# An attention block's depthwise convolution in six tap groups per half, with copied rows, and an attention matrix turned on VectorE

### What does this kernel compute?

```
h   = biasfree_layernorm(x)                        # over channels
x1  = gelu(depthwise_conv3x3(h[:, :16]))           # 16 channels
q,k,v,l = gelu(conv1x1(h[:, 16:]))                 # 8 channels each
att = softmax(avgpool(q) @ maxpool(k).T, axis=1)   # 8x8 for each image
out = concat(x1, l, att.T @ v) + x
m   = biasfree_layernorm(out)
hid = gelu(conv1x1(m));  hid += gelu(depthwise_conv3x3(hid))   # 128 channels
X   = out + conv1x1(hid)
y   = X + softmax(X Wq (X Wk).T, axis=1) (X Wv)    # over the 256 pixels of an image
```

### What was edited?

The nine taps become six groups. The centre tap and the two beside it stay single matmuls on `npad` (`ATTN_SINGLES`). For each column offset, the tap above and the tap below become one matmul (`ATTN_PAIRS`): a second buffer `npairs` holds the first 16 channels of each quadrant twice, once as they are and once two rows further up, so that 32 rows of weights hold the two taps. `npairs` lies in the memory of `prob`, which is written much later. SP fills it by 8 transfers for each half (16 partitions x 1190 elements, 4760 bytes a row), after the half's normalised input is there. Three memsets on POOL zero the border of `npad`, which the copies read.

The attention matrix is transposed by one `transpose` on DVE (32x32 blocks) and copied to `mix_w` from there; `turn` goes. The order on PE changes: two tap groups go ahead of `qk`, which is now called for each chunk; chunk 3 has its projection behind the first half's convolution. Several PSUM banks are renumbered.

```diff
+ATTN_SINGLES = (4, 3, 5)
+ATTN_PAIRS = ((0, 6), (1, 7), (2, 8))
+PAIR_RUN = 3 * IMAGE + SIDE * ROW
...
+            def place_pairs(H):
+                sp.wait_ge(normed[0], 4 * (H + 1))
+                at = G * H * IMAGE
+                for q in range(G):
+                    taken = npad[C * q:C * q + C2, :]
+                    sp.dma_start(npairs[C * q:C * q + C2, at:at + PAIR_RUN],
+                                 taken[:, at:at + PAIR_RUN]).then_inc(pairs_placed[H], 16)
+                    sp.dma_start(npairs[C * q + C2:C * (q + 1), at:at + PAIR_RUN],
+                                 taken[:, at + 2 * ROW:at + 2 * ROW + PAIR_RUN]).then_inc(pairs_placed[H], 16)
+
+            sp.wait_ge(npad_rows_zeroed, 3)
+            place_pairs(0)
+            place_pairs(1)
...
+            pool.memset(npad[:, 0:ROW], 0.0).then_inc(npad_rows_zeroed, 1)
+            pool.memset(between[:, :, 0:2 * ROW], 0.0).then_inc(npad_rows_zeroed, 1)
+            pool.memset(left, 0.0).then_inc(npad_rows_zeroed, 1)
...
+            def attn_singles(H, lo, hi, banks):
+                for i in range(lo, hi):
+                    tap = ATTN_SINGLES[i]
+                    for t in range(G):
+                        s = G * H + t
+                        for g in range(G):
+                            pe.matmul(inside(pixels(ps[quadrant(rotated(g, s)), banks[t], 0:NPIX]), tap),
+                                      c2("attn_taps")[quadrant(g), i * C:(i + 1) * C],
+                                      inside(padded(npad[quadrant(g), :], s, 1, tap), tap),
+                                      start=i == 0, stop=False)
+
+            def attn_pairs(H, lo, hi, banks, rows=range(G)):
+                pe.wait_ge(pairs_placed[H], 16 * 2 * G)
+                for i in range(lo, hi):
+                    above, below = ATTN_PAIRS[i]
+                    beside = (above + below) // 2
+                    for t in range(G):
+                        s = G * H + t
+                        for g in rows:
+                            last = pe.matmul(inside(pixels(ps[quadrant(rotated(g, s)), banks[t], 0:NPIX]), beside),
+                                             c2("attn_taps")[quadrant(g), (3 + i) * C:(4 + i) * C],
+                                             inside(padded(npairs[quadrant(g), :], s, 1, above), beside),
+                                             start=False, stop=i == 2)
...
-            attn_conv_taps(0, 0, 1, LOW)
+            attn_singles(0, 0, 2, LOW)
             pe.wait_ge(log_ready[0], 3)
             qk(0, 4)
-            attn_conv_taps(0, 1, 4, LOW)
+            qk(1, 4)
+            attn_singles(0, 2, 3, LOW)
             pool_queries(0, 5)
-            attn_conv_taps(0, 4, 6, LOW)
+            pe.wait_ge(log_ready[0], 4)
+            qk(2, 7)
             pe.wait_ge(kf_zeroed, 1)
-            pe.wait_ge(log_ready[0], 4)
-            channel_scores(0, (6, 7))
-            attn_conv_taps(0, 6, 9, LOW)
-            qk(1, 4)
-            turn(0, 5)
-            pe.wait_ge(attn_gelu, 2)
+            channel_scores(0, (5, 6))
+            attn_pairs(0, 0, 3, LOW)
+            qk(3, 7)
             mix(0, LOW)
-            pool_queries(1, 6)
+            pool_queries(1, 4)
...
-            channel_scores(1, (5, 7))
+            channel_scores(1, (5, 6))
...
-            attn_conv_taps(1, 0, 3, HIGH)
-            pe.wait_ge(log_ready[1], 1)
-            turn(1, 0)
-            attn_conv_taps(1, 3, 5, HIGH)
+            attn_singles(1, 0, 3, HIGH)
             pe.wait_ge(third_loaded, 16)
             pe.wait_ge(log_ready[1], 2)
-            pe.wait_ge(mix_ready, 2)
             fc1_all(0, LOW)
-            attn_conv_taps(1, 5, 7, HIGH)
+            attn_pairs(1, 0, 1, HIGH)
...
-            attn_conv_taps(1, 7, 8, HIGH, (2, 3))
+            attn_pairs(1, 1, 2, HIGH, (2, 3))
...
-            attn_conv_taps(1, 7, 8, HIGH, (0, 1))
-            attn_conv_taps(1, 8, 9, HIGH)
+            attn_pairs(1, 1, 2, HIGH, (0, 1))
+            attn_pairs(1, 2, 3, HIGH)
...
+                link(dve.tensor_tensor(att_blocks[:, H, :].rearrange("p (t c) -> p t c", t=G)[:, :, 0:C4], e,
+                                       att_inv[:, H, :].unsqueeze(2).to_broadcast([P, G, C4]), ALU.mult))
+                link(dve.transpose(att_turned[:, H, :], att_blocks[:, H, :]))
+                dve.tensor_copy(mix_w[:, G * H:G * (H + 1), C - C4:C],
+                                att_turned[:, H, :].rearrange("p (t c) -> p t c", t=G)[:, :, 0:C4]
                                 ).then_inc(mix_ready, 1)
```

More of the change, by code:

```diff
@@ L54 @@
 SECOND_COLS, SECOND_N = columns([
-    ("qk_w", QK), ("qk_keep", 1), ("qk_one", 1), ("attn_taps", 9 * C), ("attn_b", 1),
-    ("pool", CLASSES * P), ("ident", C4), ("keep", C),
+    ("qk_w", QK), ("qk_keep", 1), ("qk_one", 1), ("attn_taps", 6 * C), ("attn_b", 1),
+    ("pool", CLASSES * P), ("keep", C),
 ])
@@ L108, in build @@
         smax = sb("smax", [P, SLOTS, 2 * G])
+        npairs = prob[:, :, :].rearrange("p a n -> p (a n)")
         row_sum = sb("row_sum", [P, SLOTS, 2 * G])
@@ L175, in build @@
         unit_border_zeroed = sem("unit_border_zeroed")
+        npad_rows_zeroed = sem("npad_rows_zeroed")
+        pairs_placed = [sem(f"pairs_placed{H}") for H in range(HALVES)]
         centred, squared, var_ready, log_ready, rstd_ready, normed = (
@@ L229, in _ @@
             pool.memset(rows[:, :, 1:SIDE + 1, 0:1], 0.0).then_inc(unit_border_zeroed, 1)
+            between = npad[:, IMAGE - ROW:IMAGE - ROW + SLOTS * IMAGE].rearrange("p (i c) -> p i c", i=SLOTS)
+            pool.memset(npad[:, 0:ROW], 0.0).then_inc(npad_rows_zeroed, 1)
+            pool.memset(between[:, :, 0:2 * ROW], 0.0).then_inc(npad_rows_zeroed, 1)
+            left = npad[:, 0:SLOTS * IMAGE].rearrange("p (i y s) -> p i y s", i=SLOTS, s=ROW)[:, :, 1:SIDE + 1, 0:1]
+            pool.memset(left, 0.0).then_inc(npad_rows_zeroed, 1)
             pool.memset(kf[:, :, :], 0.0).then_inc(kf_zeroed, 1)
@@ L275, in variance, with qk @@
                 last.then_inc(var_ready[ln], 1)
[L277 to L285, removed]
+            def qk(k, bank):
+                pe.wait_ge(parity_split, CLASSES * (k + 1))
+                for cl in range(CLASSES):
+                    at = (k % 2 * CLASSES + cl) * QK
+                    last = pe.matmul(ps[:, bank, at:at + QK], parity[:, k, cl * P:(cl + 1) * P],
+                                     c2("qk_w"), start=True, stop=True)
                 last.then_inc(qk_proj, 1)
-            def attn_conv_taps(H, lo, hi, banks, rows=range(G)):
+            def attn_singles(H, lo, hi, banks):
                 for i in range(lo, hi):
-                    tap = TAP_ORDER[i]
+                    tap = ATTN_SINGLES[i]
[11 more added lines that the diff above has]
+                    beside = (above + below) // 2
                     for t in range(G):
@@ L294, in attn_conv_taps @@
                         for g in rows:
[L295 to L299, removed]
+                            last = pe.matmul(inside(pixels(ps[quadrant(rotated(g, s)), banks[t], 0:NPIX]), beside),
+                                             c2("attn_taps")[quadrant(g), (3 + i) * C:(4 + i) * C],
+                                             inside(padded(npairs[quadrant(g), :], s, 1, above), beside),
+                                             start=False, stop=i == 2)
+                if hi == 3:
                     last.then_inc(attn_conv, 1)
@@ L323, in channel_scores @@
                 last.then_inc(att_scores, 1)
[L325 to L333, removed]
             def mix(H, banks):
@@ L775, in _ @@
             attn_act(1, LOW)
-            qk_act(1, 4)
+            qk_act(1, 7)
             act.preload_act_table_set(exp_tables)
-            scale_queries(1, 6)
+            scale_queries(1, 4)
             square(1, 0, LOW)
@@ L988, in _ @@
             pool_keys(0)
-            softmax_in(0, (6, 7))
+            softmax_in(0, (5, 6))
             dve.wait_ge(blocks_zeroed, 1)
+            dve.wait_ge(mix_preset, 1)
             softmax_out(0)
-            dve.wait_ge(mix_preset, 1)
-            mix_weights(0, 5)
             pool_keys(1)
@@ L1120 @@
     ball = arr(L0_conv_qkvl_b).reshape(4, C4)
-    attn_taps = np.zeros((C, 9, C), f)
-    attn_taps[np.arange(C2), :, C2 + np.arange(C2)] = dw
-    attn_taps[C2:, CENTRE, 0:C4] = wall[2].T
-    attn_taps[C2:, CENTRE, C4:C2] = wall[3].T
+    attn_taps = np.zeros((C, 6, C), f)
+    for i, tap in enumerate(ATTN_SINGLES):
+        attn_taps[np.arange(C2), i, C2 + np.arange(C2)] = dw[:, tap]
+    for i, both in enumerate(ATTN_PAIRS):
+        for side, tap in enumerate(both):
+            attn_taps[C2 * side + np.arange(C2), 3 + i, C2 + np.arange(C2)] = dw[:, tap]
+    attn_taps[C2:, 0, 0:C4] = wall[2].T
+    attn_taps[C2:, 0, C4:C2] = wall[3].T
     attn_b = np.concatenate([ball[2], ball[3], arr(L0_conv_dw_b)])
@@ L1128 @@
     keep[C4 + np.arange(C4), C2 + np.arange(C4)] = 1
-    ident = np.zeros((C, C4), f)
```

(1 more changed line is left out.)

19 lines of the change are left out of this document (6 added, 13 removed).

### Where does the old version spend its time?

One profiled execution on the slowest core, in us unless ns is written; L12 is line 12 of the kernel. 1 busy time (PEld: TensorE's weight loads), 2 busy tenths in 40 slices (PEclk: granted clock), 3 DMA queues, 4 the chain that ended last, 5 costly groups with the idle time before them and its releaser, 6 DMA issues.

```text
span 117.7 us, 5736 instructions
## 1 busy us (share of the span) xinstructions
PE 101.3 (86%) x2632; PEld 58.4 (50%) x2632; DVE 75.2 (64%) x152; ACT 86.7 (74%) x204; POOL 12.1 (10%) x22
## 2 busy tenths in 40 slices
PE   0394999789999899998999799999799999997660
PEld 0042677566684446832445464534364566575330
DVE  0007992133332989799957698964746579789851
ACT  4069991851785883889567989947889989898960
POOL 5010000000000000000000000598000040002300
PEclk9999999995589999999999999999999999999999
DMA  2880000000000000000000000000000020002022
GB/s 61 277 336 16 0 6 6 0 6 0 6 6 6 8 0 6 8 6 0 6 0 6 0 6 6 0 0 6 6 6 0 0 95 0 6 15 77 0 89 89
DMA packets 1751, 3.42 MB, mean 29 GB/s; under 512 B 320, under 2 KB 576, under 8 KB 1728
## 3 DMA queue, kind: packets, MB, share of 16 engines
q1 hardware_dynamic: 1584, 3.03, 7.4%
q10 hardware_dynamic: 144, 0.03, 0.2%
HBM read 2.01 MB, written 1.05 MB: 26 GB/s over the span
## 4 chain that ended last, share of the span: by engine, by line
PE 64%; ACT 16%; DVE 11%; DMA 3%; issue 3%; ACTq 0%; DVEq 0%
PE ps L372 13%; PE ps L295 10%; ACT prob L749 6%; PE ps L455 6%; PE ps L420 4%; PE ps L483 4%; ACT hpad L700 4%; DVE unit L917 3%; DMA first<-first_in 3%; PE ps L284 3%; PE ps L262 3%; PE ps L467 3%; PE ps L448 3%; ACT prob L736 3%; PE ps L307 2%
## 5 line engine op out<-in xcount | busy, mean ns | idle before, releaser
L372 PE MATMUL ps<-hpad,third 32*32 32x450 f32 (+2 forms) x864 | 36.5, 563 | 0.6 <-ACT hpad L700 0.5
L749 ACT ACTIVATE prob<-ps,smax 128x256 f32<-128x256 f32 x56 | 25.7, 479 | 3.7 <-DVE smax L964 3.7
L917 DVE SCALAR_TENSOR_TENSOR unit<-hpad,third,unit 128x544 f32<-128x544 f32 x32 | 23.8, 796 | 0.0
L964 DVE TENSOR_REDUCE smax<-ps 128x2 f32<-128x512 f32 x26 | 16.5, 683 | 6.5 <-PE ps L467 3.4
L372 PEld LDWEIGHTS ps<-hpad,third 32*32 32x32 f32 x864 | 14.0, 103 | 8.9 <-issue 4.2
L295 PE MATMUL ps<-npad,second 32*32 32x225 f32 (+2 forms) x576 | 14.6, 390 | 0.3 <-DVE npad L841 0.3
L239 POOL TENSOR_TENSOR v_tok<-v_tok,row_inv 128x256 f32<-128x256 f32 x7 | 5.1, 738 | 94.0 <-DVE row_inv L974 94.0
L700 ACT ACTIVATE hpad<-ps,third 128x1024 f32<-128x1024 f32 x8 | 8.7, 1116 | 4.5 <-PE ps L356 2.4
L749 ACT ACTIVATION_READ_ACCUMULATOR prob<-ps,smax 128x1 f32 x56 | 11.8, 211 | 0.0
L295 PEld LDWEIGHTS ps<-npad,second 32*32 32x32 f32 x576 | 9.2, 107 | 3.4 <-issue 1.7
L483 PE MATMUL ps<-prob,v_tok 128*32 128x256 f32 x128 | 8.1, 382 | 2.3 <-ACT prob L736 1.1
(11 more groups left out here) (83 smaller groups left out, 140.4 us busy)
## 6 DMA issues: line engine op xcount, KB each, us to landing
x<-x_in SPq DMA_DIRECT2D x4, 256.0 KB, 5.2
y<-m SPq DMA_DIRECT2D x3, 256.0 KB, 2.5
third<-third_in SPq DMA_DIRECT2D x1, 456.5 KB, 6.5
second<-second_in SPq DMA_DIRECT2D x1, 453.5 KB, 5.4
y<-m SPq DMA_DIRECT2D x2, 128.0 KB, 1.9
first<-first_in ACTq DMA_DIRECT2D x1, 33.0 KB, 4.1
```

Source lines behind the costliest of these rows:

```text
L372: last = pe.matmul(inside(pixels(ps[quadrant(rotated(r, g)), banks[g], :]), tap), c3("taps")[quadrant(r), tap * C:(tap + 1) * C], inside(p ...
L749: last = act.activation(prob[:, G * (slot_turn(s) % PROBS) + g, jt * NPIX:(jt + 1) * NPIX], ps[:, banks[q], jt * NPIX:(jt + 1) * NPIX], AC ...
L917: dve.scalar_tensor_tensor(out=sums, in0=source, scalar=weight, in1=sums, op0=ALU.mult, op1=ALU.add).then_inc(unit_step, 1)
L964: dve.tensor_reduce(smax[:, s, 2 * q:2 * q + 2], ps[:, banks[q], :].rearrange("p (j i) -> p j i", j=2), AX_X, ALU.max, negate=True).then_i ...
```

### How fast was the old version?

| what | value |
|---|---|
| median of three runs | 119.14 us |
| the profiled execution | 119.45 us, span 117.7 us |
| PE busy | 101.3 us, 86% of the span |
| ACT busy | 86.7 us, 74% |
| DVE busy | 75.2 us, 64% |
| nine taps of both halves (L295), PE | 14.6 us in 576 matmuls |
| mean granted TensorE clock | 0.971 of full speed |

### What was predicted before the run?

Bound: the chain of waits to the first `hidden`, mostly PE. `mix` 2.7, centring 0.8, second norm 0.8 and ACT's wait 1.66 give −5.9 us: 119.45 − 5.9 = 113.5 us, range 112.4 to 116.8.

### Did it help?

The edit saved 3.7% of the run time.

The changed kernel took 114.59 us (median of 4 runs, 114.54 to 116.1); the kernel before, in turn with it, 119.52 (118.47 to 119.98). The ratio is 0.963 [0.952, 0.974]: faster, by 4.9 us between the medians. Ratios here are formed from undisturbed runs alone, so one can differ a little from the ratio of the medians. The profiled execution took 114.63, span 112.8. The forecast was 113.5, from 112.4 to 116.8.

What follows compares the result with a forecast made beforehand.

Steps and rivals of the forecast that it cites:

- the main forecast: Whole kernel: first `hidden` moves from 36.64 to 30.7, giving 113.5 us, own range 112.4 to 114.4, chance 0.50.
- From the end of the convolution to `hidden`: First half: pairs end at 21.05, then GELU, `mix`, second norm and the table load, with `hidden` at 30.7.
- The transfers: First half's eight copies into `npairs`: issued at 0.42 us each, last landed at 17.4, before needed at 18.95.
- The clock: PE's clock was 0.50 from 26.2 to 33.0 us before the change; forecast 1.00 at 26 to 33 us.
- Rival C: First half's pairs: transfers land late, 0.5 to 2.65 us later on PE's path, 114.0 to 116.2 us; chance 0.11.
- the port rule: Transfers: 16 partitions reach four of 16 ports; at 27 GB/s per port 0.7 us each, last landing near 18.8.
- Rival B: PE around `qk(3)`, `mix` and pooling: the clock falls again, costing 1.0 to 1.9 us, 114.5 to 115.4; chance 0.27.
- Rival D: First half's eight transfers go one after another, last landing at 27.7, so slower, 122.2 us; chance 0.06.
- The taps: Convolution on PE: six groups cost 4.20 us instead of 5.96, 1.76 us less per half at full clock.
- What hides the rest: Behind `hidden`: second half's three tap groups less fit under the four `hidden` calls on ACT as before.
- ACT's wait of 1.66 us: ACT idled 1.66 us for `fc1` ahead of the first `hidden`; forecast to go, 1.66 of the 5.9 us.
- The stall of 0.75 us: PE's unexplained loss in the second `qk`, kept in the forecast, putting `mix` at 22.8 instead of 22.45.

Runs made afterwards that it cites:

- e_two_queues: The changed kernel with POOL issuing the four shifted copies of each half and SP the four others; 116.72 us, ratio 0.990.
- e_by_ports: The changed kernel with the same sixteen transfers in another order, neighbours touching different quadrants; 115.59 us, ratio 0.975.
- e_after_again: The changed kernel as it is, measured once more; 115.04 us against 121.23 for the kernel before, ratio 0.957.
- e_nine: The changed kernel without copies, each pair as two single taps, so nine taps in the new order; 119.78 us, ratio 1.010.
- e_turn: The kernel before with only the attention matrix turned on DVE, nine taps in the old order; 120.97 us, ratio 1.021.
- e_warm_turn: The kernel before with the matrix turned on DVE alone, plus 104 added matmuls of zeros; 118.51 us against 121.40 with those matmuls alone.
- e_merge: The kernel before with the taps merged alone, by sixteen transfers, old order and `turn` kept; 121.26 us, ratio 1.006.
- e_no_copies: The changed kernel without its sixteen transfers, `npairs` only zeroed by POOL at the start; 113.9 us, ratio 0.962.
- e_warm_after: The changed kernel with 104 added matmuls of zeros; 118.72 us against 121.40 for the kernel before with the same matmuls.

### Why was the prediction right, step by step?

*Where the sum stood and fell.* The measured time lies in the stated range, but the main forecast with its own range, to 114.4, was missed by 0.2 us. From the end of the convolution to `hidden` the forecast was 30.7 − 21.05 = 9.65 us, and 31.80 − 22.41 = 9.39 came. `mix` 22.8 and 23.91, the centring 24.6 and 25.67, the logarithm 26.8 and 27.89: each about 1.1 late and no later. The step that failed lies ahead of them: the pairs started at 20.30 instead of 18.95. Two causes met there, either of which would have sufficed: the transfers, and half speed ahead of the scores.

*The transfers*, at 17.4 in the forecast, landed at 20.25. Both terms were mis-sized: an issue takes 0.59 us and comes every 0.63 (taken 0.42, upper bound 0.56), and the last landing took 2.97 (taken 1.9, upper bound 5.2). The small store was the nearest row in bytes, but these copies touch 16 partitions, and their landing grew from 2.5 to 3.2 us over the first four. The estimate by the Trainium skill ("SBUF — State Buffer", "Door 1: The DMA port swizzle"), 0.7 us a transfer and 18.8 for the last landing, was nearer. The rate, 117 GB/s, is close to the 108 of four ports at 27 each, but doesn't show that the ports limit it: SP's pace of 0.63 us a copy allows no more than 121, and `e_two_queues` reached 214. What is shown is the issue: it keeps its 0.63 us with a quarter of the data, and it alone puts the eighth copy at 17.28. Behind it the landing gets shorter with fewer bytes (1.9 us) and at first in another order (2.4 to 2.6); neither the second queue nor another order moved the last landing forward, each for a reason of its own above.

*The clock*, in this run, hid most of that. Half speed until 15.0 us put the scores' result at 20.26 (DVE's first maximum), so PE idled only 0.19 us for the transfers. In executions whose PE is early, as those of `e_by_ports` and `e_after_again`, the wait is over 1 us instead. Either way the pairs start near 20.3 to 20.6. That the early clock varies was not in the forecast at all; it had the fall at 26 us only.

*Rival C* (pairs land late, 114.0 to 116.2, chance 0.11) is thus what happened, joined by the half clock, at the lower end of its price, and the time of 114.59 lies in its interval and 0.2 above the forecast's own. I gave it too little because I argued from overlapping loads; the loads did overlap, but the chain above shows what also counts: eight issues in a row on one queue, each half as long again as I took it. The lower end of C's price, 0.5, has no working, since the port rule's 18.8 would have been in time. *Rival B*: no fall in this profile; but 0.50 from 20.3 to 23.7 in `e_by_ports`, and from 20.55 to 23.96 in `e_after_again`, the changed kernel itself, each behind the wait for the copies. B and C are one case there, which the prediction only touched ("C with a part of the clock"), and that run, 116.21 us, is still within the range. What B named as the cause, the thin stretch behind the pairs, brought no fall in either profile of the changed kernel; it also has 48 matmuls in the rows (8, 32 and 8), not 64. *Rival D* is refuted: the transfers overlap, and the first half's land about 0.7 us apart.

*The taps*: three fewer groups in each half were worth 1.76 us of PE in the forecast; in the new order they are worth 2.3 ahead of the first GELU and nearly 5 at the end (`e_nine`), because the second half's taps also hold `fc1` and the next GELU. "What hides the rest" put that saving under the `hidden` calls. Between the kernel before and the changed one that came out right: the second half's GELU follows `hidden` by 4.55 us in both. But the new order puts two taps fewer ahead of `fc1` and so more behind it, and only merging makes room for them: with nine taps, 2.51 at `hidden` grow to 3.77 at the second half's GELU.

*ACT's wait of 1.66 us* went, as forecast: 0.04 is left. Which part takes it away is shown: not the turn (1.26 left in `e_turn`, 1.27 in `e_warm_turn`), not merging with `turn` kept (1.53 left in `e_merge`); with three taps in front of `fc1` instead of five and nothing to wait for on DVE it is gone, and it is so in `e_nine` too, without merging.

*The stall of 0.75 us* that I kept in the second `qk` did not come: `mix` followed the GELU by 0.14. That is why the way from the convolution's end to `hidden` took 0.26 us less than forecast, which hid a part of the late start. A smaller stall came later on the chain, 0.24 us at 29.71.

*How much is the clock.* In the earlier trace rows the kernel before lost time at half clock from 26.2 to 33.0, the changed one nothing there. The fastest runs of all sessions are 117.25 and 114.39, 2.9 apart, and the kernels with the added matmuls 1.2 to 2.7, while the medians are 4.9 and 6.2 apart. So some 3 us or less seem to belong to the work itself and the rest to the clock's course; I can't say it more closely, because no run fixes the clock without moving the work. In part the match is luck, then: the sum started from one execution of the kernel before with such a fall, 119.45 us, and the median beside the result happened to be 119.52; in other sessions it was 119.1 to 121.23. The mean clock that each run lists doesn't sort them either: it is 1.00 in runs of the kernel before from 117.25 to 121.92 us.

*The parts together.* Merging alone gives nothing measurable, the turn and the new order without merging (`e_nine`) nothing either, and the turn alone 1.4 to 2.9 us at the held clock. The runs fit that merging frees PE only if something else is ready to use it, `qk` moved ahead and the matrix already turned; at the held clock, where the parts added nothing to the turn, that is not shown. No kernel that computes the whole reference was faster than the changed one.

### What carries over to other kernels?

Count a batch of small copies by its issues on the queue and by its data rate separately, and take the later; here a second queue shortened the issue and gave nothing. Before costing a shorter matmul chain, look for what stands behind it on the same engine (here `qk`, `turn` and `fc1`), because the gain is passed on only if those are ready. Where the granted clock differs between runs, lay stretches of profiles with the same clock course side by side, and don't judge a change of 2 us from medians alone.

### What did the runs show of the hardware?

- PE stalls with no wait in the records. They lasted 0.75 us in the earlier trace rows, 0.24 at 29.71 in the changed kernel, 0.39 in `e_nine`, 0.30 at 28.60 in `e_no_copies`, 0.84 in `e_warm_after`. Counted in recorded weight loads and matmuls they fall at instruction 961, 1217, 1473, 1729 or 2241, whatever the kernel does there: always a multiple of 256 apart. Each ended 1.2 to 1.6 us behind the end of a 16 KB packet of the queue of kind "instruction" (21.76 against 23.23 in the kernel before). Most such packets have no stall behind them, so this points to the loading of PE's instructions and does not prove it; no run varied it.
- A granted clock of 1.00 at the start of a profile may only mean that no change has been recorded yet; the length of known matmuls (3.60 against 1.93 us for 16 of `qk`) tells it.
- The issue of a 16-partition copy within SBUF costs SP 0.59 us with 19 KB as with 74 KB, against 0.43 each for two loads of `x`.
- A copy on POOL of 0.70 us made DVE's parity splits beside it 0.4 us longer, per four.
- 64 matmuls of zeros into one bank took 5.3 us, 83 ns each, at the start of `e_warm_after`; 32 taps at half clock take 1.14 in `e_turn`, 36 each. Why was not looked into.
